# A two-layer graph attention block: the gate's product with c in three passes of fp32r parts, under another timetable

## The chip, the cores and the metric

The kernel runs on one core of one Trainium2 chip. The metric is the device time of a whole execution in microseconds (us), over all 16 graphs.

## What is computed

The reference, cut to what matters (a = 0.2, masked entries are dropped from each softmax):

```python
# layer 0, then layer norm of x + L0(x)
h  = x @ W_fc.T
s  = leaky_relu(h @ a1 + (h @ a2).T)            # 512 x 512 per graph
x1 = layernorm(x + elu(softmax(where(adj, s)) @ x))
# layer 1, 8 heads of 32
q, k, v = x1 @ Wq.T, x1 @ Wk.T, x1 @ Wv.T
c    = softmax(where(adj, q @ k.T / sqrt(32))) @ v
gate = sigmoid(concat([c, x1]) @ Wg.T + bg)
out  = layernorm(x1 + gate * x1 + (1 - gate) * c)
```

x is 16 graphs x 512 nodes x 256 features, adj 16 x 512 x 512, all in fp32 or int32.

## The kernel before

The 16 graphs go through one software pipeline. One graph's scores are 32 units (8 heads x 4 tiles of 128 rows). For each unit TensorE makes a 128x512 tile of scores (`scores`, L414), VectorE adds the mask and takes the extremum (`mask_scores`, L715), ScalarE takes the exponent with its sum (`exponent`, L958), TensorE turns the tile by four transposes (`turn_probs`, L425), and VectorE or ScalarE copies it out (`copy_turned`, L705 and L949; `BY_VECTOR` lists VectorE's units). Scores and turned tiles have two PSUM banks each, `ps_s` and `ps_t`; `ps_c` gathers the product with v (`attend_v`, L440); all else shares three banks, `misc`.

The order of the work on every engine is written out by hand as a timetable. Time is counted in ticks; a graph's units stand 4 ticks apart, and graph g + 1 is `PER` = 128 ticks behind graph g. Each table (`AT_...`) holds the ticks of one step relative to the first score of its graph, and `due` says which steps of which graphs fall on a tick. Every engine walks through all ticks and issues what falls on each, so a tick sets only the place in an engine's order; semaphores make it wait. So in one stretch of time graph g is at its scores, graph g - 1 at its gate and output, and g + 1 at layer 0 and its projections. `FIRST_...` and `LAST_...` are other tables for the first and last graphs.

Four products are in fp32r parts: q, k, v and the gate's product with x1. Each operand is split into hi, the value rounded to fp32r, and lo, the rest (`split_x1`, `split_weights`), and the product is hi hi + lo hi + hi lo (`split_mm`, L406). The gate's product with c (`gate_c`, L570) is one plain fp32 matmul for each of 2 output halves and 2 halves of c. c_t, its operand, is written by VectorE (`normalise`, L723). After it come tanh on ScalarE, the gating on VectorE and GpSimd (`gated`, `gate_parts`, `gate_sum`), the turn back (`turn_y`, L646), statistics, rstd on GpSimd (`norm_2`) and the output on ScalarE (`apply`, L966).

q and k are staged as hi and lo in `stage`, eight blocks of 512: ScalarE casts (`stage_hi`), VectorE subtracts (`stage_lo`). SP, the only queue of DMAs, packs them head by head into `qk_pack`, four DMAs a head (`pack_head`), and on the same queue stand the loads of x and adjacency (`load_x`, `load_adj`) and the store (`store`). A DMA whose semaphore isn't there yet holds all behind it. `keep_going` issues matmuls whose result nobody reads.

Of the kernel before, what the change touches and what calls it, by code (L numbers as in the profile page):

```python
# [12 lines left out]
P = 128  # L13
# [45 lines left out]
AT_STAGE_LO = (-30, -25, -9, -2)
AT_STATS_2 = (261, 261)  # L60
AT_APPLY = (266, 275)
AT_COPY_RECIP = (100, 153)
AT_COPY_Z = (-112, -111, -102, -95)
AT_EXP_Z = (-113, -113, -106, -103)
AT_SCALE_H = (-96, -96, -82, -81)
AT_EXP_H = (-94, -78)
AT_TANH = (203, 218)
AT_COPY_X1 = (-56, -50)
AT_STAGE_HI = (-33, -32, -16, -5)
AT_NORM_2 = (268,)  # L70
AT_GATE_SUM = (234,)
AT_ADD_F1 = (-143, -141, -127, -115)
AT_GATE_PARTS = (182,)
AT_NORM_1 = (-67, -58)
AT_MASK_FRONT = (-161,)
# [49 lines left out]
def two_layer_gat(nc, x, adj, w_fc, w_attn, wq_t, wk_t, wv_t, wg_t, bg, eye, out):  # L125
# [36 lines left out]
    with ExitStack() as ctx:  # L162
# [16 lines left out]
        stage = sb("stage", [P, 8, N], F32R)  # L179
        qk_pack = sb("qk_pack", [P, NH, 2, N], F32R)  # L180
# [105 lines left out]
        c_done = sem("c_done")  # L286
        gate_x_mm = sem("gate_x_mm")
# [38 lines left out]
        def _(sp):  # L326
# [844 lines left out]
```

## Time and profile before

| | |
|---|---|
| Runs of the kernel | 973.91 us median of 3 (973.62 to 974.55) |
| The profiled execution, its own time | 973.1 us |
| Its span, first to last instruction | 971.3 us, 21582 instructions |
| Granted TensorE clock, mean of the span | 0.995 |

Busy time is the union of an engine's instructions. A matmul's recorded duration contains its way through the array, so consecutive matmuls overlap in the records; what one costs its engine is read from the distance between starts, or from the chain of waits, which counts only what adds to the end. The same holds, less strongly, of VectorE and ScalarE. An fp32 matmul stands as two records (x2), an fp32r one as one. In a timeline the brackets at a row's end hold the idle time before it and who ended it.

### The profile page before, as it was taken

What the parts mean: (1) busy time and instruction counts of PE and PEld (TensorE: products, weight loads), DVE (VectorE), ACT (ScalarE), POOL (GpSimd) and SP (SyncE); (2) the same over time, 40 slices, a digit from 0 to 9 for tenths busy, and PEclk for the clock granted to TensorE, in tenths of its full rate; (3) what the DMA queues carried; (4) which work ended last, traced back from release to release, by engine and by line L of the source; (5) the groups of instructions that cost most, each with busy time, mean ns of one, the idle gap of its engine ahead of it and who ended that gap; (6) DMA issues with size and microseconds to landing.
All of it is one profiled execution on the core that took longest, in us unless ns stands there. A gap on an engine that the chain in (4) does not pass through costs nothing. (4 is left out here: it accounts for less than half of the span.)

```text
span 971.3 us, 21582 instructions
## 1 busy us (share of the span) xinstructions
PE 938.6 (97%) x7002; PEld 725.8 (75%) x7002; DVE 865.9 (89%) x2371; ACT 788.9 (81%) x1905; POOL 282.5 (29%) x308
## 2 busy tenths in 40 slices
PE   6799999999999999999999999999999999999996
PEld 5586877778787787877778787777878778787664
DVE  6699899899999989999998999989999998988864
ACT  2288888978888798888879888897888879888783
POOL 2212042232313323241242315223231432322112
PEclk9899999999999999999999999999999999999999
DMA  5172603636244363524536252463624435341511
GB/s 188 45 195 72 168 23 89 174 88 153 61 110 113 88 174 87 133 60 108 137 89 173 64 126 74 99 164 88 157 65 112 103 89 152 88 109 39 127 32 44
DMA packets 64077, 103.48 MB, mean 107 GB/s; under 512 B 9280, under 2 KB 27104, under 8 KB 63968
## 3 DMA queue, kind: packets, MB, share of 16 engines
q1 hardware_dynamic: 63968, 102.11, 42.3%
q8 instruction: 58, 0.95, 0.4%
q14 instruction: 51, 0.42, 0.1%
HBM read 26.58 MB, written 8.39 MB: 36 GB/s over the span
## 5 line engine op out<-in xcount | busy, mean ns | idle before, releaser
L958 ACT ACTIVATE probs<-ps_s,s_min 128x512 f32<-128x512 f32 x512 | 360.7, 704 | 114.2 <-DVE s_min L715 103.4
L715 DVE CUSTOM_DVE_ANT_0 ps_s<-ps_s,mask_add 128x512 f32<-128x512 f32 x512 | 354.3, 695 | 62.0 <-PE ps_s L414 59.9
L425 PE MATMUL ps_t<-ident,probs 128*128 128x128 f32 x2048 | 309.8, 274 | 2.3 <-DVE probs_t L705 0.5
L425 PEld LDWEIGHTS ps_t<-ident,probs 128*128 128x128 f32 x2048 | 247.3, 140 | 84.0 <-issue 36.7
L414 PE MATMUL ps_s<-qk_pack 128*128 128x512 f32 x512 | 254.5, 497 | 4.3 <-ACT probs L958 2.3
L949 ACT COPY probs_t<-ps_t 128x512 f32<-128x512 f32 x368 | 220.1, 598 | 0.3 <-PE ps_t L425 0.3
L414 PEld LDWEIGHTS ps_s<-qk_pack 128*128 128x128 f32 x512 | 96.5, 189 | 50.0 <-ACT probs L958 23.5
L528 PE MATMUL misc<-x_in,z_t 128*128 128x256 f32 x512 | 127.2, 382 | 2.3 <-ACT z_t L978 2.2
L440 PE MATMUL ps_c<-probs_t,v 128*32 128x256 f32 x2048 | 124.2, 382 | 0.0
L1107 POOL TENSOR_TENSOR diff<-x_t,c_t 128x1024 f32<-128x1024 f32 x15 | 35.7, 2382 | 250.2 <-DVE c_t L723 250.2
L958 ACT ACTIVATION_READ_ACCUMULATOR probs<-ps_s,s_min 128x1 f32 x512 | 107.8, 210 | 0.0
L528 PEld LDWEIGHTS misc<-x_in,z_t 128*128 128x128 f32 x512 | 91.7, 191 | 12.8 <-ACT z_t L978 2.9
L705 DVE COPY probs_t<-ps_t 128x512 f32<-128x512 f32 x144 | 98.5, 684 | 0.0
L1092 POOL TENSOR_SCALAR mask_add<-adj_in 128x1024 bf16<-128x1024 int32 x15 | 54.8, 3652 | 147.8 <-issue 145.6
L406 PE MATMUL misc<-x_hi,w_hi 128*128 128x512 f32 x190 | 93.6, 493 | 2.8 <-DVE x_lo L864 1.7
L440 PEld LDWEIGHTS ps_c<-probs_t,v 128*32 128x32 f32 x2048 | 59.7, 109 | 46.3 <-issue 12.9
L1081 POOL TENSOR_SCALAR z<-z,f 128x512 f32<-128x512 f32 x64 | 44.8, 704 | 141.7 <-DVE z_max L730 141.7
L406 PE MATMUL misc<-x_lo,w_hi 128*128 128x512 f32 x190 | 75.8, 399 | 0.0
L406 PE MATMUL misc<-x_hi,w_lo 128*128 128x512 f32 x190 | 74.9, 394 | 0.0
L715 DVE DVE_READ_ACCUMULATOR2_ANT s_min<- 128x1 f32 x512 | 72.2, 141 | 0.0
L570 PE MATMUL misc<-c_t,w_gc 128*128 128x512 f32 x124 | 63.7, 595 | 0.0
L986 ACT ACTIVATE z<-z,z_bias 128x512 f32<-128x512 f32 x64 | 47.1, 743 | 15.0 <-DVE z_bias L835 15.0
(107 smaller groups left out, 1415.1 us busy)
## 6 DMA issues: line engine op xcount, KB each, us to landing
qk_pack<-stage SPq DMA_DIRECT2D x512, 128.0 KB, 2.8
adj_in<-adj SPq DMA_DIRECT2D x16, 1024.0 KB, 7.2
x_in<-x SPq DMA_DIRECT2D x16, 512.0 KB, 4.0
out<-y_out SPq DMA_DIRECT2D x15, 512.0 KB, 3.2
out<-y_out SPq DMA_DIRECT2D x2, 256.0 KB, 2.3
probs_t<-wq_t SPq DMA_DIRECT2D x1, 256.0 KB, 5.9
probs_t<-wk_t SPq DMA_DIRECT2D x1, 256.0 KB, 6.1
probs_t<-wv_t SPq DMA_DIRECT2D x1, 256.0 KB, 6.2
```

Of the source, the lines that this page charges most:

```text
L406: last = mm(dst, a, c, start=start and n == 0, stop=stop and n == len(pairs) - 1)
L414: mm(ps_s[u % 2][:], qk_pack[:, h, 0, qt * P:qt * P + P], qk_pack[:, h, 1], start=True, stop=True).then_inc(s_mm, 1)
L425: last = turn(ps_t[u % 2][:, kt * P:kt * P + P], probs[:, u % 2, kt * P:kt * P + P], ident[:])
L440: last = mm(ps_c[j * DK:j * DK + DK, qh * 2 * P:qh * 2 * P + 2 * P], v[:, kt, h * DK:h * DK + DK], probs_t[:, qq % 2, j, kt], start=(kt == ...
L528: last = mm(agg_bank(g, t)[:, t % 2 * H:t % 2 * H + H], z_t[:, mt, t * P:t * P + P], x_in[:, g % 2, mt], start=(mt == 0), stop=(mt == NT - 1))
L570: last = mm(gate_bank(g, oh)[:], w_gc[:, kt, oh * P:oh * P + P], c_t[:, kt], start=False, stop=(kt == KT - 1))
L705: vec.tensor_copy(probs_t[:, qq % 2, j, :, r * P:r * P + P], ps_t[u % 2][:].rearrange("p (k q) -> p k q", k=NT)).then_inc(p_vector, 1)
L715: vec.tensor_tensor_reduce(ps_s[u % 2][:], ps_s[u % 2][:], mask_add[:, g % 2, qt], -SCALE, BIG, ALU.add, ALU.min, s_min[:, u:u + 1]).then_ ...
L949: nc.scalar.copy(probs_t[:, qq % 2, j, :, r * P:r * P + P], ps_t[u % 2][:].rearrange("p (k q) -> p k q", k=NT)).then_inc(p_scalar, 1)
L958: fun(probs[:, u % 2], ps_s[u % 2][:], ACT.Exp, bias=s_min[:, u:u + 1], scale=-1.0, accum_out=s_sum[:, h, qt:qt + 1]).then_inc(s_exp, 1)
L986: fun(z[:, t], z[:, t], ACT.Exp, bias=z_bias[:, t:t + 1], accum_out=z_sum[:, t:t + 1]).then_inc(z_exp, 1)
L1092: gp.tensor_scalar(mask_add[:, g % 2, 0:2], adj_in[:, 0:2], 0.0, MASKED, ALU.is_equal, ALU.mult).then_inc(mask_a, 1)
```

## The change

It does eight things.

- The gate's product with c becomes three fp32r passes over parts of c and of its weights (`gate_c`). The weights' half goes through `split_weights` as a fifth matrix, so `w_gc` is gone and `w_hi`, `w_lo` have five parts.
- c's parts are made new: `split_c_hi`, two casts a graph on ScalarE, and `split_c_lo`, two subtractions, the first half on GpSimd, the second on VectorE. They lie in the first four blocks of `stage`, so ScalarE waits for the next graph's scores of those heads (seven units) before it writes c_hi, and `stage_hi` waits for the gate product before it writes q again.
- `y_out` is no longer a tile of its own but lies in `th`, so `tanh` waits for the store of the graph before and no longer for `u_done`.
- `BY_VECTOR` has ten units instead of nine: one copy a graph moves from ScalarE to VectorE.
- On the queue heads 5 to 8 (numbered 4 to 7 in the code) come at ticks 6 to 24, right behind the first four, where they stood at 31 to 50; x and adjacency come after.
- At the start SP loads the second graph's x and the identity (for the transposes) ahead of the first adjacency, where both stood behind it.
- The fillers at the start: 5 no longer before f2's turn but after x1's turn, 17 for 16, and 23 for 14.
- All other tables have new ticks, and the banks of `misc` are dealt anew, with other waits for them.

```diff
-AT_LOAD_X = (-324,)
-AT_LOAD_ADJ = (-221,)
-AT_PACK = (-22, -16, -10, -4, 31, 38, 50, 44)
+AT_LOAD_X = (-320,)
+AT_LOAD_ADJ = (-182,)
+AT_PACK = (-18, -12, -6, 0, 6, 12, 18, 24)
...
-AT_PROJECT_V = (5, 6, 15, 16)
+AT_PROJECT_V = (0, 6, 12, 19)
...
-AT_GATE_C = (188, 201, 211, 218)
+AT_GATE_C = (192, 196, 206, 208)
...
+AT_C_HI = (162, 176)
+AT_C_LO = (175, 186)
...
-AT_RECIP = (92, 140)
-AT_RESIDUAL = (-88, -75)
+AT_RECIP = (75, 136)
+AT_RESIDUAL = (-86, -70)
...
-AT_NODE = (-280, -235, -226, -222)
+AT_NODE = (-294, -234, -229, -229)
...
-WEIGHTS_IN = -220
+WEIGHTS_IN = -181
-BY_VECTOR = (1, 2, 4, 6, 9, 16, 19, 20, 26)
+BY_VECTOR = (0, 1, 5, 6, 7, 10, 15, 19, 21, 22)
+C_LO_BY_POOL = (0,)
...
-BANK_AGG = (0, 2)
+BANK_AGG = (1, 2)
...
+LAST_C_HI = (114, 175)
+LAST_C_LO = (116, 176)
...
+        c_hi = stage[:, 0:2]
+        c_lo = stage[:, 2:4]
...
+        y_out = th[:].rearrange("p k (t i) -> p (k t) i", t=2)
...
-        y_out = sb("y_out", [P, NT, H])
-        w_hi = sb("w_hi", [P, 4, KT, H], F32R)
-        w_lo = sb("w_lo", [P, 4, KT, H], F32R)
-        w_gc = sb("w_gc", [P, KT, H])
+        w_hi = sb("w_hi", [P, 5, KT, H], F32R)
+        w_lo = sb("w_lo", [P, 5, KT, H], F32R)
...
-            keep_going(5)
...
-                pe.wait_ge(c_done, 2 * g + kt + 1)
-                last = mm(gate_bank(g, oh)[:], w_gc[:, kt, oh * P:oh * P + P], c_t[:, kt],
-                          start=False, stop=(kt == KT - 1))
+                pe.wait_ge(c_lo_done[kt], g + 1)
+                if g == 0 and n == 0:
+                    pe.wait_ge(w_lo_done, 5)
+                cols = slice(oh * P, oh * P + P)
+                pairs = [(w[:, 4, kt, cols], a[:, kt]) for w, a in ((w_hi, c_hi), (w_lo, c_hi), (w_hi, c_lo))]
...
+                if g == 0 and kt == 1:
+                    keep_going(5)
...
+            def split_c_lo(g, half):
+                dve.wait_ge(c_hi_done, 2 * g + half + 1)
+                vec.tensor_tensor(c_lo[:, half], c_t[:, half], c_hi[:, half].bitcast(F32), ALU.subtract).then_inc(c_lo_done[half], 1)
...
-                wait(act, u_done, g)
+                wait(act, stored, 16 * g)
...
+                if n == 0:
+                    wait(act, gate_mm, 2 * (g - 1))
...
+            def split_c_hi(g, half):
+                act.wait_ge(c_done, 2 * g + half + 1)
+
+                act.wait_ge(s_mm, U * min(g + 1, B - 1) + Q - 1)
+                nc.scalar.copy(c_hi[:, half], c_t[:, half]).then_inc(c_hi_done, 1)
...
+            def split_c_lo(g, half):
+                pool.wait_ge(c_hi_done, 2 * g + half + 1)
+                gp.tensor_tensor(c_lo[:, half], c_t[:, half], c_hi[:, half].bitcast(F32), ALU.subtract).then_inc(c_lo_done[half], 1)
```

The order as built shows it at three places. TensorE, where a graph's gate stands between the scores of the next (L570 is `gate_c` before, L589 and L604 the turn of x1); before:

```order
L425 MATMUL ps_t<-ident,probs 128x128 x4
L589 MATMUL misc<-ident,hx 128x128 x4
L570 MATMUL misc<-c_t,w_gc 128x512
L414 MATMUL ps_s<-qk_pack 128x512
L425 MATMUL ps_t<-ident,probs 128x128 x4
L414 MATMUL ps_s<-qk_pack 128x512
L425 MATMUL ps_t<-ident,probs 128x128 x4
L589 MATMUL misc<-ident,hx 128x128 x4
L570 MATMUL misc<-c_t,w_gc 128x512
L406 MATMUL misc<-x_hi,w_hi 128x512
L406 MATMUL misc<-x_hi,w_lo 128x512
L406 MATMUL misc<-x_lo,w_hi 128x512
```

and now (L415 is `split_mm`, `stage,w_hi` the parts of c; L423 the scores, L434 the turned probabilities):

```order
L434 MATMUL ps_t<-ident,probs 128x128 x4
L415 MATMUL misc<-stage,w_hi 128x512
L415 MATMUL misc<-stage,w_lo 128x512
L415 MATMUL misc<-stage,w_hi 128x512
L604 MATMUL misc<-ident,hx 128x128 x4
L423 MATMUL ps_s<-qk_pack 128x512
L434 MATMUL ps_t<-ident,probs 128x128 x4
L415 MATMUL misc<-stage,w_hi 128x512
L415 MATMUL misc<-stage,w_lo 128x512
L415 MATMUL misc<-stage,w_hi 128x512
```

Each fp32 row has become three fp32r rows, in the same kind of gap between units.

VectorE, from the scores' extremum (L715, then L729) over the second half of the residual (L819, then L837) to the statistics; before:

```order
L715 ISA ps_s,s_min<-ps_s,mask_add 128x512
L715 ISA s_min 128x1
L819 SCALAR_TENSOR_TENSOR hx<-hx,x_in 128x512
L826 SCALAR_TENSOR_TENSOR ey<-ey,hx 128x512
L715 ISA ps_s,s_min<-ps_s,mask_add 128x512
L715 ISA s_min 128x1
L715 ISA ps_s,s_min<-ps_s,mask_add 128x512
L715 ISA s_min 128x1
L846 BN_STATS stats<-ey 128x6 x2
L850 BN_AGGR mean_var<-stats 128x2 x2
```

and now:

```order
L729 ISA ps_s,s_min<-ps_s,mask_add 128x512
L729 ISA s_min 128x1
L729 ISA ps_s,s_min<-ps_s,mask_add 128x512
L729 ISA s_min 128x1
L837 SCALAR_TENSOR_TENSOR hx<-hx,x_in 128x512
L775 TENSOR_TENSOR stage<-c_t,stage 128x512
L844 SCALAR_TENSOR_TENSOR ey<-ey,hx 128x512
L729 ISA ps_s,s_min<-ps_s,mask_add 128x512
L729 ISA s_min 128x1
L864 BN_STATS stats<-ey 128x6 x2
L868 BN_AGGR mean_var<-stats 128x2 x2
```

The subtraction `stage<-c_t,stage` has come between residual and elu sum (L826, then L844), and all three stand one unit later than the residual did.

SP, in the middle of the program, from the end of head 4's parts (L356, then L366) on; before:

```order
L356 DMA qk_pack<-stage 32x2x512 x3
L356 DMA qk_pack<-stage 32x1024
L356 DMA qk_pack<-stage 32x2x512
L362 DMA out<-y_out 128x4x256
L356 DMA qk_pack<-stage 32x2x512 x2
L356 DMA qk_pack<-stage 32x1024
L356 DMA qk_pack<-stage 32x2x512
L339 DMA adj_in<-adj 128x4x512
L356 DMA qk_pack<-stage 32x2x512 x2
L356 DMA qk_pack<-stage 32x1024
L356 DMA qk_pack<-stage 32x2x512 x3
```

and now, over the same rows' numbers:

```order
L366 DMA qk_pack<-stage 32x2x512 x3
L366 DMA qk_pack<-stage 32x1024
L366 DMA qk_pack<-stage 32x2x512 x3
L366 DMA qk_pack<-stage 32x1024
L366 DMA qk_pack<-stage 32x2x512
L372 DMA out<-th 128x4x256
L343 DMA x_in<-x 128x4x256
L349 DMA adj_in<-adj 128x4x512
L366 DMA qk_pack<-stage 32x2x512 x2
```

The adjacency stood between head 5's parts and the rest; now store, x and adjacency (L372, L343, L349) follow each other behind the eighth head.

## Rows read from the trace of the kernel before

**Rows 1.** The page: engines' shares, and the costliest VectorE group with its waits.

```profile
PE 938.6 (97%) x7002; PEld 725.8 (75%) x7002; DVE 865.9 (89%) x2371; ACT 788.9 (81%) x1905; POOL 282.5 (29%) x308
...
L715 DVE CUSTOM_DVE_ANT_0 ps_s<-ps_s,mask_add 128x512 f32<-128x512 f32 x512 | 354.3, 695 | 62.0 <-PE ps_s L414 59.9
```

**Rows 2.** Windows: stretch, length, busy PE, PEld, DVE, ACT, POOL, clock, DMA share, GB/s.

```profile
467.00:524.56 57.56, 57.15 (x434) 44.32 (x433) 53.53 (x148) 49.19 (x120) 18.04 (x19) 1.00 0.46 111
...
0.00:64.00 64.00, 48.25 (x257) 40.63 (x258) 46.73 (x138) 25.01 (x58) 13.88 (x20) 0.95 0.50 143
```

**Rows 3.** Timeline: start, duration, what. ScalarE at the output, TensorE at v.

```profile
507.97 1.02 ACT L966 ACTIVATE y_out<-misc,mean_rstd,rstd 128x256 f32<-128x256 f32 x2 [0.79 <-POOL mean_rstd L1072]
...
509.05 0.39 PE L406 MATMUL misc<-w_hi,x_hi 128*128 128x256 f32 x1 [0.35 <-ACT y_out L966]
```

**Rows 4.** The chain that ended last: start, length, what.

```profile
875.91 0.86 PE misc L570 x2
877.44 0.70 PE misc L406 x3
```

**Rows 5.** Groups of instructions (busy, mean ns), then VectorE's timeline.

```profile
L1023 ACT CAST stage<-misc 128x512 fp32r<-128x512 f32 x64 | 37.1, 579 | 8.1 <-PE misc L406 8.1
...
L1098 POOL TENSOR_TENSOR diff<-x_t,c_t 128x512 f32<-128x512 f32 x2 | 2.5, 1270 | 4.2 <-DVE c_t L723 4.2
...
467.00 0.69 DVE L723 TENSOR_TENSOR c_t<-ps_c,recip_b 128x512 f32<-128x512 f32 x1
467.60 0.68 DVE L705 COPY probs_t<-ps_t 128x512 f32<-128x512 f32 x1
```

**Rows 6.** Timelines of GpSimd and VectorE, and x_in's readers (ns min/median/max).

```profile
470.23 1.05 POOL L1109 TENSOR_SCALAR summ<-c_t 128x1024 f32<-128x1024 f32 x1
...
470.74 1.08 DVE L819 SCALAR_TENSOR_TENSOR hx<-hx,x_in 128x512 f32<-128x512 f32 x1
...
L819 DVE SCALAR_TENSOR_TENSOR hx<-hx,x_in x31: 691/694/1093, 28.6 to 872.9; 128x512 f32<-128x512 f32 x31
...
490.25 2.38 POOL L1077 TENSOR_TENSOR summ<-summ,diff 128x1024 f32<-128x1024 f32 x1
...
491.90 1.00 DVE L783 CUSTOM_DVE_ANT_0 unused<-x_in,wf 128x256 bf16<-128x256 f32 x1
...
492.84 0.41 DVE L783 CUSTOM_DVE_ANT_0 unused<-x_in,wf 128x256 bf16<-128x256 f32 x1
```

**Rows 7.** SP's timeline, and the page's DMA issues (KB each, us to landing).

```profile
491.40 10.36 SPq L356 DMA_DIRECT2D qk_pack<-stage  x16
...
qk_pack<-stage SPq DMA_DIRECT2D x512, 128.0 KB, 2.8
adj_in<-adj SPq DMA_DIRECT2D x16, 1024.0 KB, 7.2
x_in<-x SPq DMA_DIRECT2D x16, 512.0 KB, 4.0
```

**Rows 8.** Timeline of the start, all engines.

```profile
9.23 0.69 DVE L770 TENSOR_SCALAR mask_add<-adj_in 128x1024 bf16<-128x1024 int32 x1 [0.57 <-DMA adj_in<-adj]
9.45 2.50 PE L399 MATMUL ps_t<-ident 128*128 128x128 f32 x10 [4.50 <-DMA ident<-eye]
...
12.85 0.69 DVE L730 CUSTOM_DVE_ANT_0 z<-misc,mask_add 128x512 f32<-128x512 f32 x1 [2.32 <-PE misc L451]
...
26.76 0.84 ACT L997 ACTIVATE hx<-misc,z_rec 128x256 f32<-128x256 f32 x2 [3.37 <-DVE z_rec L841]
...
41.31 0.63 PE L406 MATMUL misc<-x_hi,w_lo 128*128 128x512 f32 x1
...
42.76 0.40 PE L406 MATMUL misc<-x_lo,w_hi 128*128 128x512 f32 x1
```

**Rows 9.** The tail: VectorE's last c_t (timeline), and the last gate products (chain).

```profile
957.43 0.69 DVE L723 TENSOR_TENSOR c_t<-ps_c,recip_b 128x512 f32<-128x512 f32 x1 [3.15 <-PE ps_c L440]
...
959.30 1.72 PE ps_s L570 x4
```

More of the change, by code:

```diff
@@ L59 @@
[L59 to L75, printed above, removed]
-AT_MASK_BACK = (-132,)
@@ new lines @@
+AT_TURN_X1 = (-55, -49)
+AT_PROJECT_QK = (-42, -37, -33, -25, -16, -13, -12, -5)
+AT_TURN_Y = (253, 262)
+AT_NORMALISE = (112, 174)
+AT_C_HI = (162, 176)
+AT_C_LO = (175, 186)
+AT_MASK_Z = (-145, -137, -130, -125)
+AT_LEAKY = (-141, -115, -110, -107)
+AT_COPY_V = (16, 21)
+AT_GATED = (228,)
+AT_NODE = (-294, -234, -229, -229)
+AT_RECIP = (75, 136)
+AT_RESIDUAL = (-86, -70)
+AT_ELU = (-83, -69)
+AT_BIAS = (-118,)
+AT_Z_RECIP = (-99,)
+AT_STATS_1 = (-80, -65)
+AT_SPLIT_X1 = (-51, -48)
+AT_STAGE_LO = (-24, -22, -10, -4)
@@ new lines @@
+AT_STATS_2 = (262, 262)
+AT_APPLY = (265, 267)
+AT_COPY_RECIP = (98, 158)
+AT_COPY_Z = (-115, -109, -104, -90)
+AT_EXP_Z = (-118, -116, -112, -107)
+AT_SCALE_H = (-100, -98, -79, -79)
+AT_EXP_H = (-93, -77)
+AT_TANH = (198, 215)
+AT_COPY_X1 = (-58, -52)
+AT_STAGE_HI = (-27, -26, -16, -8)
+AT_NORM_2 = (269,)
+AT_GATE_SUM = (235,)
+AT_ADD_F1 = (-142, -134, -126, -123)
+AT_GATE_PARTS = (185,)
+AT_NORM_1 = (-65, -56)
+AT_MASK_FRONT = (-160,)
+AT_MASK_BACK = (-132,)
+AT_X1_FRONT = (-62,)
+AT_X1_BACK = (-60,)
@@ L286, in two_layer_gat @@
         c_done = sem("c_done")
+        c_hi_done = sem("c_hi_done")
+        c_lo_done = [sem(f"c_lo_done{k}") for k in range(2)]
         gate_x_mm = sem("gate_x_mm")
@@ L448, in turn_f2 @@
                     pe.wait_ge(wf_done, 1)
-                wait(pe, x1_copied, 2 * (g - 1) + 2)
+                if g >= 2:
+                    wait(pe, rec_copied, 2 * (g - 2) + 1)
+                else:
+                    wait(pe, h_done, 4 * (g - 1) + 2)
                 for t in range(NT):
@@ L509, in turn_z @@
                         wait(pe, z_masked, 4 * g + 4)
+                if t == 1:
+                    wait(pe, v_done, 2 * (g - 1) + 1)
+                if t == 2:
+                    wait(pe, v_done, 2 * (g - 1) + 2)
                 if t == 3:
-                    wait(pe, z_copied, 4 * g + 3)
+                    if g >= 2:
+                        wait(pe, rec_copied, 2 * (g - 2) + 2)
+                    else:
+                        wait(pe, z_copied, 4 * g + 2)
                 for mt in range(NT):
@@ L522, in aggregate @@
                 if n == 4:
[L523 to L526 removed]
+                    wait(pe, z_copied, 4 * g + 3)
                 for mt in (2 * part, 2 * part + 1):
@@ L558, in gate_x @@
                         else:
-                            wait(pe, rec_copied, 2 * g + 2)
+                            if g + 1 < B:
+                                wait(pe, v_done, 2 * (g + 1) + 2)
+                            else:
+                                wait(pe, applied, 4 * (g - 1) + 2)
                 cols = slice(oh * P, oh * P + P)
@@ L931, in _ @@
                     stage_lo(g, n)
+                for g, half in due(AT_C_LO, tick, B, [(B - 1, LAST_C_LO)]):
+                    if half not in C_LO_BY_POOL:
+                        split_c_lo(g, half)
                 for g, n in due(AT_STATS_2, tick, B, [(B - 2, LAST_BUT_ONE_STATS_2)]):
@@ L1052, in _ @@
                     stage_hi(g, n)
+                for g, half in due(AT_C_HI, tick, B, [(B - 1, LAST_C_HI)]):
+                    split_c_hi(g, half)
         @block.gpsimd
@@ L1139, in _ @@
                     x1_rows(g)
+                for g, half in due(AT_C_LO, tick, B, [(B - 1, LAST_C_LO)]):
+                    if half in C_LO_BY_POOL:
+                        split_c_lo(g, half)
 def kernel(**inputs):
```

102 lines of the change are left out of this document (37 added, 65 removed).

## The prediction

> **What bounds the kernel now.** I read the page's shares first [rows 1]: TensorE 97%, VectorE 89%, ScalarE 81%, GpSimd 29%. An average says little of a software pipeline, so next came stretches of exactly one graph, cut where the second half of c_t is written: 57.56 us [rows 2], and within 0.03 of it for all graphs from the second to the twelfth. In one such period TensorE is busy 57.15 us of 57.56, VectorE 53.53, ScalarE 49.19, GpSimd 18.04. The chain that ended last (in the page) runs nearly wholly over TensorE. So whatever leaves TensorE in the steady state should shorten the period, until VectorE, 3.6 us behind, takes over. TensorE isn't purely at work either: there are places where it waits for others. The plainest is after the output's layer norm: ScalarE waits 0.79 us for GpSimd's mean_rstd, and TensorE's projection of v then waits 0.35 us for the bank that ScalarE empties [rows 3].
>
> **The gate's product with c.** Before, one product 128x128 by 128x512 in fp32 stands in the trace as two instructions, and takes 0.86 us in the chain; three passes of fp32r parts, as the gate's product with x already does them, take 0.70 us [rows 4]. The 0.16 us is gained 4 times a graph: 0.64 us. Fifteen graphs lie before the last one's end: 15 x 0.64 = **-9.6 us**. The last graph's own products are counted with the tail. Nothing else on TensorE changes in number but the fillers at the start.
>
> **The parts of c.** ScalarE gets two casts a graph; the nearest row is its cast to stage, 0.579 us, and the one copy of turned probabilities that goes from it to VectorE takes 0.60 us away [rows 5]. ScalarE's net is +0.56 us in 57.56, on an engine idle for 8 us: nothing, covered by that idleness. If the cover were gone, it costs 0.56 x 15 = 8 us. VectorE gets one subtraction and one copy a graph. Their durations are 0.69 and 0.68, but consecutive operations of this size begin 0.60 us apart [rows 5], so it's +1.2 us of its time. GpSimd gets one subtraction, 1.27 us by the row of that very shape [rows 5], on an engine idle two thirds of the time. The subtraction's result is wanted much later by tick numbers (GpSimd at 175, VectorE at 186, TensorE at 192 and 196, a tick being 0.45 us): covered by over 4 us.
>
> **What VectorE may get back.** Two of its operations in each period are long only while GpSimd runs beside them. The residual takes 1.08 us (0.69 at its shortest) while GpSimd makes summ, and the first node term 1.00 under the gate's sum, the next 0.41 [rows 6]. Together 0.39 + 0.59 = 1.0 us. The new timetable moves these: the residual's second half from tick 53 to 58 and GpSimd's parts from 54 to 57, and the first node term from 104 to 90, ahead of the sum at 106. Bounds for the net of VectorE: +2.5 a graph (nothing back, and the new GpSimd operation holds a VectorE one for its whole 1.27) to +0.2. I take zero exposed: at +1.2 VectorE would be at 54.7 us of 56.9, still behind TensorE.
>
> These rows agree with a rule of the Trainium skill ("SBUF — State Buffer", section "Who interferes with whom"): a VectorE instruction with two SBUF inputs, or in a 2-port mode, and a GpSimd instruction reading SBUF exclude each other for a whole instruction. That rule speaks against the change: both subtractions c - c_hi have two SBUF inputs, and GpSimd's reads SBUF. By the rule alone the sum would lose up to 1.27 us a graph more; it's part of the slower rival below.
>
> **The queue.** Before, SP issued heads 1 to 4, then the store, head 5, the adjacency, and the rest of heads 5 to 8. Issue alone takes 0.65 us a DMA, 16 in 10.36 us, and a part lands 2.8 us after its issue [rows 7]. Now all 32 go in one run, then store, x and adjacency. Head 1's scores stand at tick 0, the first parts are ready 22 ticks ahead instead of 25: 10 us, against 4 x 0.65 us of issue and 2.8 us of landing. Head 5 is wanted at tick 64, and is issued near tick 0: early. The store comes after 32 issues instead of behind ScalarE's output, near where it is now. x and adjacency now wait for the residual at tick 58; the adjacency needs 7.2 us to land and is wanted at 96, 17 us later, behind x (4.0 us) [rows 7]: 6 us of cover, without which GpSimd's mask is late. I cost the queue at nothing. y_out now lies in th, so tanh waits for the store of the graph before, some 40 ticks earlier: nothing, save perhaps in the tail.
>
> **The start.** x of the second graph and the identity go ahead of the first adjacency, whose mask now begins at 9.23 us [rows 8]; 0.5 MB more ahead of it costs between nothing and half of a whole adjacency's 7.2 us, and I take 1.5. But the first masked z begins at 12.85 us, since TensorE first waits for the identity until 9.45, then runs 5 fillers for about 2.5 us, and only then turns f2 [rows 8]. Without the fillers and with the identity earlier, f2 is ready by about 10, so the adjacency sets it: 9.2 + 1.5 + two masks (1.2) = 11.9: -0.9. VectorE has a fifth weight to split (0.45 + 0.6), and its chain to z_rec is what ScalarE waits 3.37 us for: +1.05. Later 5 fillers stand between the turned x1 and the first projections, of which some nine matmuls took 0.63 us each against 0.40 a little later [rows 8], in the first 64 us, whose granted clock is 0.95 where a later period has 1.00 [rows 2, 8]: up to -2.0, I take -1.1. Start: **-1.0 us**, bounds -2.8 and +3.
>
> **The tail.** After the last c_t at 957.43 only the gate is left [rows 9]. A cast (0.5) and a subtraction (0.6) with their hand-overs (0.2) come between it and the products, and three of the four products follow at 0.16 less each: 1.3 - 0.5 = **+0.8 us**; bounds +0.3 and +2.5 (tanh waiting for the store of the graph before).
>
> **Sum.** The profiled execution took 973.1 us, 0.8 below the median of the runs, 973.91. 973.1 - 9.6 + 0 - 1.0 + 0.8 = 963.3; against the median it is 964.1. I say **964 us**.
>
> **Rivals.**
> (A) The waits go too: the 0.35 us behind the layer norm [rows 3] and a third of the 1.0 us in which GpSimd holds VectorE [rows 6] reach TensorE as well, 0.7 us a graph. 964 - 15 x 0.7 = 953.5. For it: the overlaps with GpSimd end, and in ticks 8 to 24 the projections of v are spread out (0, 6, 12, 19 instead of 5, 6, 15, 16). Against: the chain turn_y, statistics, rstd, output is as tight as before.
> (B) Slower: VectorE's added work lands on the scores' chain. A score's path is TensorE, VectorE, ScalarE, TensorE with two banks, and TensorE waits as soon as VectorE is behind by two units. If all of the 1.2 us shows, each period gains 1.2 - 0.64 = 0.56 us: 15 x 0.56 - 1.0 + 0.8 + 973.9 = 982. It decides as soon as more than 0.64 of the 1.2 us is exposed. For it: VectorE is at 93% and three two-input operations (residual, subtraction, elu) now stand in a row beside GpSimd's parts. Against: VectorE itself waits 59.9 us in all for the scores [rows 1], 3.7 a graph.
> (C) TensorE's saving only becomes waiting, because the chain of the scores sets the period: 973.9 - 0.2 = 974, the same. For it: the same 59.9 us show that VectorE and TensorE wait on each other. Against: TensorE's 57.15 of 57.56 busy [rows 2].
> That the change doesn't do what it says is excluded: three fp32r matmuls stand in the order for each fp32 one.
>
> **Chances.** Forecast 0.56, A 0.16, C 0.08, B 0.20. A difference under about 0.2% (1.9 us) can't be told from none here. So faster 0.72, same 0.08, slower 0.20. The range goes from just under A to the middle between C and B, 952 to 978, which leaves some 0.1 below it and 0.1 above.
>
> **What would show it.** The period should be near 56.9 us, with TensorE still above 98% and VectorE near 53.5; VectorE's residual and first node term near 0.69 and 0.41. Three passes at 0.70 us a product. First masked z near 12 us, first projections at full clock. Last c_t to end of products: 4.4 us instead of 3.6. I'm wrong if the period is at or above 57.6; if TensorE then waits for VectorE's minima or exponents, it's B, and if its idle time is spread, C.

## The result, and the profile after

The changed kernel takes 945.61 us (median of 4 runs, 944.18 to 946.47), the kernel before on the same chip 973.86 (973.62 to 974.55): ratio 0.9712, 95% interval 0.97 to 0.9725. The prediction was 964 us with a range of 952 to 978: the sign was right, the gain of 28 us nearly three times the 10 us forecast, and the time lies outside the range. Two executions further on, one of `fourth_pass` (3301.83 us) and one of `new_gate_new_copies` (1201.44 us at a mean granted clock of 0.766, where the other three have 0.972 to 0.975), are left out of the times given here.

The page, shares and the costliest VectorE group, to be held against [rows 1]:

```profile
PE 913.7 (97%) x7086; PEld 738.7 (78%) x7086; DVE 850.3 (90%) x2405; ACT 792.9 (84%) x1921; POOL 301.2 (32%) x324
...
L729 DVE CUSTOM_DVE_ANT_0 ps_s<-ps_s,mask_add 128x512 f32<-128x512 f32 x512 | 354.1, 695 | 60.0 <-PE ps_s L423 57.5
```

Windows, one graph between two writes of c_t's second half, and the start (columns as in [rows 2]):

```profile
481.01:536.46 55.45, 55.45 (x438) 45.20 (x436) 52.06 (x150) 49.39 (x121) 19.17 (x21) 1.00 0.45 115
0.00:64.00 64.00, 47.77 (x280) 40.58 (x281) 48.73 (x145) 26.33 (x62) 13.72 (x20) 1.00 0.50 137
```

The period fell from 57.56 to 55.46 us, where 56.9 was forecast. TensorE has lost its last idle time (57.15 of 57.56 busy before, 55.45 of 55.45 now). **VectorE is 1.5 us less busy a graph, though it has a subtraction and a copy more**; the prediction names 53.5, and 54.7 where it counts nothing back. Its long operations are gone from the steady periods (one elu sum, at 71.8 us, still takes 0.93). Tiles and lines (ns min/median/max, first to last start), for [rows 6]:

```profile
L837 DVE SCALAR_TENSOR_TENSOR hx<-hx,x_in x31: 686/691/696, 29.0 to 846.9; 128x512 f32<-128x512 f32 x31
L801 DVE CUSTOM_DVE_ANT_0 unused<-x_in,wf x128: 410/421/425, 5.7 to 779.4; 128x256 bf16<-128x256 f32 x128
L813 DVE COPY s_wide<-s_rec x32: 426/426/628, 78.3 to 923.5; 128x512 f32<-128x512 f32 x32
```

The third line is one that the prediction hadn't looked at. `s_wide` is the copy that spreads the reciprocals ahead of their turn (`AT_RECIP`). It runs twice a graph, and in the kernel before both were held: one while GpSimd makes the mask, the other, less, while it makes z. Timelines of the kernel before, GpSimd's and VectorE's:

```profile
486.50 3.65 POOL L1092 TENSOR_SCALAR mask_add<-adj_in 128x1024 bf16<-128x1024 int32 x1 [10.48 <-issue]
...
486.70 1.12 DVE L795 COPY s_wide<-s_rec 128x512 f32<-128x512 f32 x1
...
507.92 0.69 POOL L1081 TENSOR_SCALAR z<-z,f 128x512 f32<-128x512 f32 x1
...
508.29 0.60 DVE L795 COPY s_wide<-s_rec 128x512 f32<-128x512 f32 x1
```

So four of VectorE's operations were held in a period: 0.39 + 0.59 + 0.69 + 0.17 = 1.84 us, where I had 1.0. With 1.2 us of new work that makes VectorE 0.64 us less busy; what makes up the rest of the 1.5 isn't shown. ("Held" means here that the operation is longer than at other times while GpSimd works beside it.)

The output's place [rows 3], now ScalarE's timeline:

```profile
492.93 1.02 ACT L987 ACTIVATE th<-misc,mean_rstd,rstd 128x256 f32<-128x256 f32 x2 [0.45 <-POOL mean_rstd L1104]
```

ScalarE waits 0.45 us there, not 0.79, and TensorE's wait behind it (4.5 us in all before, 13 times) has gone from the waits. The new GpSimd subtraction and the queue [rows 5, 7], from the page (groups, then DMA issues):

```profile
L1129 POOL TENSOR_TENSOR stage<-c_t,stage 128x512 fp32r<-128x512 f32 x16 | 20.5, 1282 | 204.3 <-ACT stage L1053 204.3
...
qk_pack<-stage SPq DMA_DIRECT2D x512, 128.0 KB, 2.3
adj_in<-adj SPq DMA_DIRECT2D x16, 1024.0 KB, 6.5
```

The subtraction takes what the row of its shape promised (1.27), and a packing DMA lands in 2.3 instead of 2.8 us.

The whole span splits at two points that stand at the same tick in both kernels, the first and the last write of c_t's second half. Before, they lie at 121.61 and 957.43 of 971.3 us; now at 121.67 and 927.11 of 942.4.

| part of the span | before | after | difference | sum's term |
|---|---|---|---|---|
| start, to the first | 121.61 | 121.67 | +0.1 | -1.0 |
| 15 graphs between | 835.82 | 805.44 | -30.4 | -9.6 |
| tail, from the last | 13.9 | 15.3 | +1.4 | +0.8 |

The start, timeline of VectorE and then of TensorE's first projections (for [rows 8]):

```profile
11.36 0.69 DVE L788 TENSOR_SCALAR mask_add<-adj_in 128x1024 bf16<-128x1024 int32 x1 [2.10 <-DMA adj_in<-adj]
11.97 0.69 DVE L793 TENSOR_SCALAR mask_add<-adj_in 128x1024 bf16<-128x1024 int32 x1
12.80 0.69 DVE L744 CUSTOM_DVE_ANT_0 z<-misc,mask_add 128x512 f32<-128x512 f32 x1
...
39.59 0.39 PE L415 MATMUL misc<-x_hi,w_lo 128*128 128x512 f32 x1
39.81 0.40 PE L415 MATMUL misc<-x_lo,w_hi 128*128 128x512 f32 x1
```

The first masked z begins at 12.80, as before (12.85), not at 11.9. The adjacency came 2.1 us later instead of my 1.5, so its masks end only when the old chain would have. The first projections do run at full clock: starts 0.22 us apart, durations 0.39 to 0.40, granted clock 1.00 over the first 64 us where it was 0.95. This execution is the fastest of the four, with a mean clock of 0.998 where the others have 0.994 or 0.995 and spans of 943.8 to 944.7 us, so its start need not be typical. Two later runs with the same start (`fourth_pass`, `two_passes`) have the first 32 us at 0.95, the next 32 at 1.00, and the first of these writes of c_t at 121.27 and 121.70.

The tail, from the chain that ended last (for [rows 9]):

```profile
927.11 0.70 DVE c_t L737
...
927.84 0.63 ACT stage L1053
...
928.49 1.22 DVE stage L775
...
929.75 0.96 PE misc L415 x3
930.72 1.38 PE ps_s L415 x6
```

From c_t to the last product's end it is 932.10 - 927.11 = 5.0 us, where 3.6 was and 4.4 was forecast. The difference is the subtraction, which takes 1.22 us and not 0.6, while GpSimd makes its own difference of the gate, 1.26 us long, beside it from 927.89 on. Six passes in 1.38 us confirm 0.69 us a product [rows 4], 0.23 a pass.

### The profile page after: what moved, and what is told of

Read it like the earlier page. It is cut to its first block, busy times and chain, and to the rows that moved or that the text cites. A ratio compares the mean times of both kernels' runs of the same rounds, so it can differ in the third digit from the quotient of the medians.

```text
span 942.4 us, 21833 instructions
## 1 busy us (share of the span) xinstructions
PE 913.7 (97%) x7086; PEld 738.7 (78%) x7086; DVE 850.3 (90%) x2405; ACT 792.9 (84%) x1921; POOL 301.2 (32%) x324
## 4 chain that ended last, share of the span: by engine, by line
PE 88%; DVE 1%; ACT 0%; issue 0%; POOL 0%; ACTq 0%; POOLq 0%
PE ps_t L434 22%; PE misc L415 22%; PE ps_s L423 13%; PE ps_c L449 12%; PE misc L540 10%; PE misc L528 3%; PE misc L660 1%; PE misc L488 1%; PE misc L604 1%; PE misc L463 1%; ACT probs L979 0%; PE ps_s L415 0%; PE ps_t L409 0%; DVE ps_s L729 0%; DVE stage L775 0%
## 5 line engine op out<-in xcount | busy, mean ns | idle before, releaser
L729 DVE CUSTOM_DVE_ANT_0 ps_s<-ps_s,mask_add 128x512 f32<-128x512 f32 x512 | 354.1, 695 | 60.0 <-PE ps_s L423 57.5
L434 PE MATMUL ps_t<-ident,probs 128*128 128x128 f32 x2048 | 307.2, 272 | 1.7 <-ACT probs_t L970 1.1
L434 PEld LDWEIGHTS ps_t<-ident,probs 128*128 128x128 f32 x2048 | 251.3, 140 | 59.2 <-issue 11.5
L423 PE MATMUL ps_s<-qk_pack 128*128 128x512 f32 x512 | 232.3, 454 | 3.2 <-ACT probs L979 1.6
L970 ACT COPY probs_t<-ps_t 128x512 f32<-128x512 f32 x352 | 207.6, 590 | 0.3 <-PE ps_t L434 0.3
L423 PEld LDWEIGHTS ps_s<-qk_pack 128*128 128x128 f32 x512 | 96.5, 189 | 37.7 <-issue 19.3
L719 DVE COPY probs_t<-ps_t 128x512 f32<-128x512 f32 x160 | 109.2, 682 | 0.0
L979 ACT ACTIVATION_READ_ACCUMULATOR probs<-ps_s,s_min 128x1 f32 x512 | 104.9, 205 | 0.0
L415 PE MATMUL misc<-x_hi,w_hi 128*128 128x512 f32 x190 | 88.7, 467 | 1.1 <-DVE stage L887 1.1
L1129 POOL TENSOR_TENSOR stage<-c_t,stage 128x512 fp32r<-128x512 f32 x16 | 20.5, 1282 | 204.3 <-ACT stage L1053 204.3
L415 PE MATMUL misc<-x_lo,w_hi 128*128 128x512 f32 x190 | 75.0, 395 | 0.0
L415 PE MATMUL misc<-x_hi,w_lo 128*128 128x512 f32 x190 | 74.4, 392 | 0.0
L729 DVE DVE_READ_ACCUMULATOR2_ANT s_min<- 128x1 f32 x512 | 72.8, 142 | 0.0
L1007 ACT ACTIVATE z<-z,z_bias 128x512 f32<-128x512 f32 x64 | 46.5, 726 | 15.3 <-DVE z_bias L853 14.9
L415 PE MATMUL misc<-stage,w_hi 128*128 128x512 f32 x124 | 54.2, 437 | 1.8 <-DVE stage L775 1.8
```

The lines of the kernel that those rows point to most:

```text
L415: last = mm(dst, a, c, start=start and n == 0, stop=stop and n == len(pairs) - 1)
L423: mm(ps_s[u % 2][:], qk_pack[:, h, 0, qt * P:qt * P + P], qk_pack[:, h, 1], start=True, stop=True).then_inc(s_mm, 1)
L434: last = turn(ps_t[u % 2][:, kt * P:kt * P + P], probs[:, u % 2, kt * P:kt * P + P], ident[:])
L719: vec.tensor_copy(probs_t[:, qq % 2, j, :, r * P:r * P + P], ps_t[u % 2][:].rearrange("p (k q) -> p k q", k=NT)).then_inc(p_vector, 1)
L729: vec.tensor_tensor_reduce(ps_s[u % 2][:], ps_s[u % 2][:], mask_add[:, g % 2, qt], -SCALE, BIG, ALU.add, ALU.min, s_min[:, u:u + 1]).then_ ...
L970: nc.scalar.copy(probs_t[:, qq % 2, j, :, r * P:r * P + P], ps_t[u % 2][:].rearrange("p (k q) -> p k q", k=NT)).then_inc(p_scalar, 1)
```

## Experiments: the gate or the timetable

"Period" is the median distance between writes of c_t's second half, a number that neither start nor tail touches. Theory at the outset: the timetable does most of it, by taking VectorE's operations out from under GpSimd's and by evening out the waits. The rival: the three passes free more than their 0.16 us each.

**The new gate under the old timetable.** All ticks, banks and lists are those of before, the gate is new, c's parts stand at the new ticks. From the changed kernel to this run, cut:

```diff
-AT_GATE_C = (192, 196, 206, 208)
+AT_GATE_C = (188, 201, 211, 218)
...
 AT_C_HI = (162, 176)
 AT_C_LO = (175, 186)
...
-BY_VECTOR = (0, 1, 5, 6, 7, 10, 15, 19, 21, 22)
+BY_VECTOR = (1, 2, 4, 6, 9, 16, 19, 20, 26)
```

> The kernel before with the new gate alone: three fp32r passes, c's parts in stage, y_out in th, a fifth split weight; every old tick and bank kept. Theory 1 (the products give their 0.16 us each, the timetable gives the rest): TensorE's work falls by 0.64 us a graph, and what VectorE gets in addition (0.6 us a graph) shows at most in part: 962 to 970 us, a period of 56.9 to 57.4. Rival 2 (the three passes give most of the 28 us, more than their length says, since an fp32 product holds up more than itself): 950 us or less. Rival 3 (without the new ticks the added work on VectorE and ScalarE eats it all): 973 us or more.

979.9 us, ratio 1.0064 (1.005 to 1.0077), period 57.82: **0.25 longer than before**. The change to the gate alone makes the kernel slower. Theory 1 is missed by 10 us; rival 3 holds.

**The old gate under the new timetable.**

```diff
-                pe.wait_ge(c_lo_done[kt], g + 1)
...
-                last = split_mm(gate_bank(g, oh)[:], pairs, start=False, stop=(kt == KT - 1))
+                pe.wait_ge(c_done, 2 * g + kt + 1)
+                last = mm(gate_bank(g, oh)[:], w_gc[:, kt, oh * P:oh * P + P], c_t[:, kt],
+                          start=False, stop=(kt == KT - 1))
```

> The changed kernel with the gate's product with c back to one fp32 matmul: no parts of c are made; ticks, banks, queue order and copies stay new. Theory 1: 945.6 + 60 x 0.16 = 955 us, less about 1 us in the tail, period 56.1. Rival 2: 965 us or more. Rival 3 (the parts cost as much as the passes save, the timetable is all): 946 us or less.

952.58 us, ratio 0.9783 (0.977 to 0.9796), period 56.13. The timetable, with all else of the change but the gate, takes 1.44 us a period, and the gate, on top of it, 0.66. Split at the same two points, this run's 15 graphs take 815.46 us: 20.4 less than before by the tables, and 10.0 less again by the gate, against -9.6 in the sum. The start is 120.74, 0.9 us less than with the gate and its fifth weight (1.05 in the sum), but starts of runs with the same tables lie up to 0.4 apart. A window of this run:

```profile
457.49:513.62 56.13, 56.13 (x434) 44.43 (x433) 51.87 (x150) 48.54 (x119) 17.68 (x19) 1.00 0.45 114
```

TensorE has the same 434 records as in [rows 2], with the same gate, and no idle time, yet they fill 56.13 us here and 57.15 there. So at least 1.0 us of TensorE's busy time before was not work that had to be there.

**What a pass is worth.** One pass more (lo lo), and one less, which leaves c_hi w_lo out of the computation:

```diff
-... for w, a in ((w_hi, c_hi), (w_lo, c_hi), (w_hi, c_lo))]
+... for w, a in ((w_hi, c_hi), (w_lo, c_hi), (w_hi, c_lo), (w_lo, c_lo))]
```

> The changed kernel with a fourth pass (lo times lo) in each gate product with c: 4 x 0.23 us more TensorE work a graph. If TensorE alone sets the period: 945.6 + 64 x 0.23 = 960 us. If the chain of the scores or VectorE sets it, the pass hides in waits: under 952 us.

> The changed kernel with the weights' lo part left out of the gate's product with c (two passes; this leaves out part of the computation): 4 x 0.23 us less TensorE work a graph. If TensorE alone sets the period: 945.6 - 14.7 = 931 us. If VectorE and the scores' chain are already about as long: 938 us or more.

Four passes: 959.8 us, period 56.37, +0.90 for 4 x 0.23 us: TensorE's time comes through whole. Two passes: 938.52 us, period 55.11, -0.36 of the 0.92 that went. So in the changed kernel TensorE sets the period, and some 0.4 us below it stands another bound. Here is the window of the two-pass run; TensorE is no longer busy throughout, VectorE at 52.0 is not full either:

```profile
457.65:512.76 55.11, 54.94 (x436) 44.22 (x432) 51.99 (x150) 49.21 (x121) 19.15 (x21) 1.00 0.45 116
```

## Experiments: what in the timetable

**Four tables back.** Reciprocals' copy, residual, elu sum and node terms return to their old ticks, all else as changed:

```diff
-AT_NODE = (-294, -234, -229, -229)
-AT_RECIP = (75, 136)
-AT_RESIDUAL = (-86, -70)
-AT_ELU = (-83, -69)
+AT_NODE = (-280, -235, -226, -222)
+AT_RECIP = (92, 140)
+AT_RESIDUAL = (-88, -75)
+AT_ELU = (-87, -74)
```

> The changed kernel with VectorE's reciprocals, residual, elu sum and node terms at their old ticks, nothing else. Theory 1 (the timetable gains by taking two-input and copying operations of VectorE out from under GpSimd's long ones): the long rows come back (wide copy 1.1, residual 1.08, node term 1.0), VectorE's busy time rises by 1 us or more a period, and at least half of the timetable's 1.4 to 2.3 us a period is lost: 956 us or more. Rival (the holds lie in VectorE's slack, the order on TensorE is what gained): under 949 us.

1002.15 us, ratio 1.0298 (1.0279 to 1.0317), period 59.62: +4.15, nearly four times what the same tables save in the kernel before (next run). A timeline of VectorE in that run, long rows only, and GpSimd's beside them:

```profile
503.72 1.12 DVE L813 COPY s_wide<-s_rec 128x512 f32<-128x512 f32 x1
...
508.93 2.21 DVE L801 CUSTOM_DVE_ANT_0 unused<-x_in,wf 128x256 bf16<-128x256 f32 x1
...
503.53 3.65 POOL L1124 TENSOR_SCALAR mask_add<-adj_in 128x1024 bf16<-128x1024 int32 x1 [9.89 <-issue]
508.48 2.37 POOL L1109 TENSOR_TENSOR summ<-summ,diff 128x1024 f32<-128x1024 f32 x1 [1.30 <-DVE diff L762]
```

A node term that takes 0.42 us alone begins under GpSimd's sum and ends 0.29 after it, 2.21 us in all. The residual, which theory 1 also expected at 1.08, stays at 0.69: held are the copy and the node term, by 2.5 us a period.

**The same four tables new in the kernel before**, the edit above the other way round.

> The kernel before with only those four tables new. Theory 1: the long rows are gone and the period falls by 0.7 us or more: under 963 us. Rival: within 3 us of 973.7.

966.2 us, ratio 0.9929 (0.9915 to 0.9944), period 56.50: -1.07. Its window shows TensorE full and VectorE 1.8 us lighter than in [rows 2], without any work removed:

```profile
467.00:523.50 56.50, 56.50 (x435) 44.34 (x433) 51.70 (x148) 48.81 (x119) 17.43 (x19) 1.00 0.47 114
```

So these tables make up 1.07 of the 1.44 us, if moved together. TensorE's wait behind the output, which rival A named beside the holds, is gone here too, though the output's ticks are the old ones. The time fell by only 7.5 us (theory 1 had said 963 or less), where 15 x 1.07 is 16: the start is 5.9 us longer (first second-half c_t at 127.55 instead of 121.61). Moved alone (next), the node terms lengthen it by 4.5 us, residual and elu sum by 4.1, the copy by 0.9.

**One table each in the kernel before.**

> The kernel before with only the node terms' ticks new. The one hold of 0.59 us a period goes: if a hold counts by its length, 973.7 - 3 to - 8 = 966 to 971 us. Rival: within 2 us of 973.7.

> The kernel before with only the reciprocals' ticks new (75 and 136 for 92 and 140). The wide copy under the mask (1.12 for 0.43 to 0.60 us) goes: 967 to 971 us. Rival: within 2 us of 973.7.

> The kernel before with only residual's and elu sum's ticks new. The hold of 0.39 us goes: 969 to 972 us. Rival: within 2 us of 973.7, or slower, since the rows of x1 come later.

| moved in the kernel before | us | ratio (95%) | period, difference | VectorE held in a period, us (1.84 before) |
|---|---|---|---|---|
| node terms | 974.04 | 1.0003 (0.9994 to 1.0012) | -0.30 | 1.25 |
| reciprocals' copy | 968.62 | 0.9946 (0.993 to 0.9961) | -0.43 | 1.65 |
| residual and elu sum | 979.31 | 1.0057 (1.0044 to 1.0071) | +0.20 | 1.45 |
| all four | 966.2 | 0.9929 (0.9915 to 0.9944) | -1.07 | 0 |

The parts add up to -0.53, not -1.07, and the periods don't follow the held time. With residual and elu sum moved, the residual takes 0.69 us in the steady state, a hold of 0.39 us is gone, and the period is longer. With the copy moved, both its holds are gone, but the first node term takes 1.67 us instead of 1.00 (timelines, GpSimd's and VectorE's):

```profile
431.48 2.38 POOL L1077 TENSOR_TENSOR summ<-summ,diff 128x1024 f32<-128x1024 f32 x1
...
432.47 1.67 DVE L783 CUSTOM_DVE_ANT_0 unused<-x_in,wf 128x256 bf16<-128x256 f32 x1
```

Every one of these moves also changes what stands before what on VectorE, and no run takes a hold away without moving the operation. So that the four tables are worth 1.07 is shown; how much of it is the held time and how much the new places is not.

**One table back in the changed kernel.**

```diff
-AT_RECIP = (75, 136)
+AT_RECIP = (92, 136)
```

> The changed kernel with only the first entry of the reciprocals' copy back at its old tick, 92 instead of 75. In the kernel before, the move of this table alone was worth 0.43 us a period. Theory (a held VectorE copy costs about as much wherever the rest of the timetable stands): s_wide's longest rows come back to 900 to 1130 ns, and the period rises by 0.3 to 0.6 us, 950 to 955 us. Rival (the new timetable has less slack, so that one hold costs more than it did before; all four tables together cost 4.15 us there against 1.07 before): over 0.8 us a period, 958 us or more. Third (the copy at tick 92 meets no GpSimd operation in the new timetable): within 0.15 us, s_wide at 427 ns throughout.

963.28 us, ratio 0.9897 (0.9881 to 0.9914), period 56.65: +1.18, so the rival (over 0.8) holds. It is nearly three times the 0.43 that moving both entries of this table gave in the kernel before. The timeline shows what waits, from GpSimd's mask to ScalarE's exponent:

```profile
483.03 3.65 POOL L1124 TENSOR_SCALAR mask_add<-adj_in 128x1024 bf16<-128x1024 int32 x1 [9.93 <-issue]
...
483.22 1.12 DVE L813 COPY s_wide<-s_rec 128x512 f32<-128x512 f32 x1
...
484.27 0.68 DVE L719 COPY probs_t<-ps_t 128x512 f32<-128x512 f32 x1
484.40 0.66 PE L488 MATMUL misc<-ident,s_wide 128*128 128x128 f32 x4 [0.61 <-DVE s_wide L813]
...
485.64 0.69 ACT L979 ACTIVATE probs<-ps_s,s_min 128x512 f32<-128x512 f32 x1 [1.96 <-DVE s_min L729]
```

Beside the mask the copy takes 1.12 us instead of 0.43. TensorE stands 0.61 us waiting for it, since the turn of the reciprocals is at tick 99 now, 7 behind the copy, and was at 102, 10 behind. And the scores' extremum, queued behind this copy and the next, keeps ScalarE 1.96 us. The edit thus brings back a hold and a shorter distance; the two weren't run apart.

**Projections back, queue back.**

```diff
-AT_PROJECT_V = (0, 6, 12, 19)
+AT_PROJECT_V = (5, 6, 15, 16)
```

```diff
-AT_LOAD_ADJ = (-182,)
-AT_PACK = (-18, -12, -6, 0, 6, 12, 18, 24)
+AT_LOAD_ADJ = (-221,)
+AT_PACK = (-22, -16, -10, -4, 31, 38, 50, 44)
```

> The changed kernel with the four projections of v at the old ticks 5, 6, 15, 16 in place of 0, 6, 12, 19. If spreading TensorE's work is what the timetable gains: 952 us or more. If not: within 3 us of 945.6.

> The changed kernel with the parts of heads 5 to 8 and the adjacency's load at their old ticks on the queue. If the queue's order matters to the end: 949 us or more. If it is covered, as the prediction had it: within 2 us of 945.6.

Projections: 950.62 us (0.9771, 0.9754 to 0.9788), period 55.85, +0.38, between the two expectations. Queue: 946.7 us (0.973, 0.9712 to 0.9748), period 55.49, +0.02: these two tables of the queue are worth nothing in a period, as the sum had it. The start of the profiled execution is 2.1 us longer (123.77), the median of the times 1.1.

**Projections together with the four tables in the kernel before.**

> The kernel before with VectorE's four tables new and the projections of v at 0, 6, 12, 19. If these five tables are the timetable's gain: a period of 56.1 to 56.2 us as new_times_old_gate (56.13). If the other tables count: near 56.5 us.

975.36 us (1.002, 1.0011 to 1.0029), period 57.13, near neither of the two expectations. Spread projections cost 0.63 us a period there, and are worth 0.38 in the changed kernel. A theory in which each table has its own price falls with this run.

**The list of copies.** The new ten units with the new gate under the old ticks, and the old nine in the changed kernel. The lists share three units, so thirteen change hands, one net. The second edit:

```diff
-BY_VECTOR = (0, 1, 5, 6, 7, 10, 15, 19, 21, 22)
+BY_VECTOR = (1, 2, 4, 6, 9, 16, 19, 20, 26)
```

> The old timetable with the new gate and the new BY_VECTOR (ten copies on VectorE, nine before). If it's ScalarE's added 1.2 us that lengthened the period, taking one copy of 0.6 us off it brings it under 57.5 us. If it's VectorE's added work: 58.0 us or more.

> The changed kernel with the old list of copied units, nine on VectorE instead of ten, so that one copy a graph goes back to ScalarE; nothing else differs. Theory (the list of copies is part of the timetable and fits the new ticks only): the period rises by 0.2 to 0.6 us over 55.47, and the time to 949 to 955 us. Rival (VectorE is next behind TensorE, at 52.1 of 55.5 us busy, and one copy less of 0.68 us frees it): the period falls by up to 0.3 us, the time to 941 to 945 us. Second rival (covered either way): within 0.1 us, 944 to 947 us.

The first gave 1082.39 us (ratio 1.1119, 1.11 to 1.1137), a loss so far beyond both expectations that it doesn't tell VectorE's added work from ScalarE's; nothing is read from its trace here. The second gave 1052.84 us, ratio 1.0818 (1.0799 to 1.0836), with steady periods of 62.1 us at a granted clock of 1.00 and 63.8 at 0.97 in turn: a loss of 107 us where all three expectations stayed under 10. The waits of that run (us in total, times, longest):

```profile
ACT probs L979 <- DVE s_min L729: 168.0, 193, 3.2
DVE ps_s L729 <- PE ps_s L423: 152.8, 186, 3.3
PE ps_t L434 <- ACT probs_t L970: 65.2, 68, 2.0
```

and the same waits in the changed kernel:

```profile
ACT probs L979 <- DVE s_min L729: 88.5, 161, 2.5
DVE ps_s L729 <- PE ps_s L423: 57.5, 126, 1.2
...
PE ps_t L434 <- ACT probs_t L970: 1.1, 3, 0.6
```

TensorE's turn waits 65 us for ScalarE to empty the bank, 1 us in the changed kernel, although ScalarE has only one copy more in a period (50.2 of 63.8 us busy). No operation of VectorE is held in these periods. So the list isn't a matter of balance alone: it says beside which other work each copy stands, and of the two lists each was far slower under the other's ticks. Which unit does it wasn't tried.

## Experiments: the parts of c

**The parts made, and not used, under the old timetable**; the product stays fp32 and only waits for them.

> The old timetable; the parts of c are made by ScalarE, GpSimd and VectorE as in old_times_new_gate, but the product stays one fp32 matmul, which waits for them. If making the parts is what costs under the old ticks and the three passes still give their length, the period is 57.82 + 0.64 = 58.4 us or more. If the passes themselves gained nothing there (TensorE waits anyway), it is 57.8 to 58.0.

985.02 us (1.0116, 1.0099 to 1.0133), period 58.20: making the parts (and waiting for them) costs 0.63 us a period, and the passes then give back 0.38 (58.20 to 57.82); 58.20 lies between the two expectations. The elu sum, in both of these runs:

```profile
L839 DVE SCALAR_TENSOR_TENSOR ey<-ey,hx x31: 691/693/1661, 29.1 to 884.0; 128x512 f32<-128x512 f32 x31
```

1661 ns at its longest, once in every period, and 694 in the kernel before: it begins beside the subtraction that GpSimd now makes, 1.27 us long.

**Four tables new, with the new gate, other ticks old.**

> The old timetable with the new gate (as old_times_new_gate, 979.9 us) and with the four tables of VectorE (reciprocals, residual, elu sum, node terms) new. Theory 1: once VectorE isn't held by GpSimd, the gate's 0.64 us a graph comes through: 966.2 - 8 = 956 to 960 us, period near 55.9. Rival (the old timetable's other places keep the gate's gain from showing): 964 us or more.

980.33 us (1.0066, 1.0053 to 1.0078), period 57.25. Elu sum, residual and node terms are at 693, 694 and 426 ns at most, and still the new gate costs 57.25 - 56.50 = 0.75 us. The rival holds. A hold of these operations is therefore not what makes the parts cost time in the old timetable, or not alone; what does stays open.

**Both subtractions on GpSimd in the changed kernel.**

```diff
-C_LO_BY_POOL = (0,)
+C_LO_BY_POOL = (0, 1)
```

> The changed kernel with both subtractions c - c_hi on GpSimd, none on VectorE. If VectorE's 0.6 us is hidden behind TensorE and nothing is held: 945 to 946 us. If GpSimd's second subtraction of 1.27 us, which by the Trainium skill (SBUF — State Buffer, section Who interferes with whom) excludes a VectorE operation with two SBUF inputs, meets the residual or the elu sum: those rows lengthen and it takes 948 us or more.

953.17 us (0.979, 0.9776 to 0.9805), period 55.95: +0.48, though VectorE has one operation less. Timelines, GpSimd's and VectorE's:

```profile
518.71 1.60 POOL L1129 TENSOR_TENSOR stage<-c_t,stage 128x512 fp32r<-128x512 f32 x1
...
519.20 1.66 DVE L844 SCALAR_TENSOR_TENSOR ey<-ey,hx 128x512 f32<-128x512 f32 x1
```

Both are long at once: the subtraction takes 1.60 us instead of 1.28, the elu sum 1.66 instead of 0.69. VectorE gave away 0.69 us and lost 0.97. The Trainium skill ("SBUF — State Buffer", section "Who interferes with whom") has the rule that a VectorE instruction with two SBUF inputs contends with a GpSimd instruction that reads SBUF; this trace agrees, as the elu sum has two such inputs and the subtraction reads SBUF. The rows of `s_wide` above, a copy with one SBUF input, fall under its other half, the 2-port modes, if that copy runs in one, which no row shows.

The rule doesn't fit all rows of this case. In the changed kernel VectorE's gating (`diff`, from `th` and `diff`) has two SBUF inputs and stands, in thirteen graphs, wholly inside GpSimd's mask, which reads SBUF (timelines, GpSimd's and VectorE's):

```profile
528.69 3.65 POOL L1124 TENSOR_SCALAR mask_add<-adj_in 128x1024 bf16<-128x1024 int32 x1 [9.92 <-issue]
...
530.86 1.22 DVE L762 SCALAR_TENSOR_TENSOR diff<-th,diff 128x1024 f32<-128x1024 f32 x1
```

It takes 1.22 us there and 1.22 in the two graphs without a mask beside it, while the copy beside the same mask took 1.12 us instead of 0.43. The measurement decides: which pairs of operations lengthen each other has to be read from rows.

## Why the prediction was wrong

- **The gate's products, -9.6 us: held** in the changed kernel, -10.0 over 15 graphs, 0.66 a period, 0.69 us a product. It is no property of the gate: under the old timetable the same edit costs 0.25.
- **The parts of c at nothing: true only in the new timetable.** The sum called them covered by idle engines. In the old one making them costs 0.63 us a period, half of the 1.2 us that rival B put on the path, and after the passes +0.25 is left, the sign that B had. Idle time of an engine is not cover; the places where the operations stand decide.
- **"I take zero exposed" for what VectorE gets back, and nothing for all other ticks: the step that failed.** The sum counted VectorE as 3.6 us behind TensorE, so that its time could not show, and TensorE's 57.15 busy us of 57.56 as work, which left new ticks 0.4 us to gain. The tables alone gave 1.44 us a period, 20.4 us in all, 1.07 of it with the four tables around the held operations; the same products then took TensorE 56.13 us. How a late VectorE reaches TensorE is seen in one run, with the copy back at its old tick: the extremum queued behind it is late, through it the exponent, and TensorE itself waits 0.61 us for the copy. That held time is the measure of it is not shown: the single tables don't follow it. Rival A named the holds and the wait behind the output and priced them at 0.7 together, half of what the tables gave. I had also found two of the four held operations: `s_wide` was missed, and moving it alone gave 0.43.
- The other 0.37 us (56.50 to 56.13) is what the remaining ticks, banks and lists do together. The spread projections alone cost 0.63 on that base, where the changed kernel gains 0.38 by them, so it isn't assigned.
- **Rival C** ("TensorE's saving becomes waiting") is excluded in the changed kernel by the fourth pass, whose 0.92 us show as 0.90, and partly true just below: of the pass that was left out only 0.36 came through.
- **The queue at nothing: held** in a period (+0.02). **The start, -1.0: wrong, +0.1**: the adjacency came 2.1 later where I took 1.5, and the masked z began at 12.80, not 11.9. **The tail, +0.8: mis-sized**, +1.4, the 0.6 being the last subtraction, 1.22 us long beside GpSimd's difference.
- The tests named beforehand did what they should: residual and node term at 0.69 and 0.42 came as forecast, and with the period at 55.46 and VectorE at 52.06 they pointed to the failed step at once.

## What to carry to other kernels

In a software pipeline whose order is written by hand, look for operations that are long now and short at other times, and list all of them with what runs beside them. Don't take the idle time of the held engine for cover, nor the busy time of the full one for work. Neither bounds what a new order can give. A new order can't be priced table by table: moving the reciprocals' copy gave 0.43 us a period in one timetable, and half of that move taken back cost 1.18 in the other; spreading the projections cost 0.63 or gave 0.38, so a change that brings its own timetable needs a wide range. And a faster product can lose as long as its preparation hasn't found its place: here the same one cost 0.25 us a period or gave 0.66.

## What the runs showed of the hardware

- Beside GpSimd's mask (3.65 us) a VectorE copy takes 1.12 us instead of 0.43, beside its sum (2.37 us) a node term 1.00 to 2.21 instead of 0.42, beside its subtraction an elu sum 1.66 instead of 0.69. The held operation didn't always last to GpSimd's end: beside the mask it ended 2.3 us before. And the gating of two SBUF inputs isn't held by that mask at all (1.22 us with it and without).
- The list of copied units, in which thirteen of 32 change hands and one copy of 0.6 us net, was worth 107 us in the changed kernel. The busy time of VectorE (52.2 us) and ScalarE (50.2 us) in a period hardly differs from the changed kernel's (52.1 and 49.4); what differs are the waits, and in some periods the granted clock (0.97).
- TensorE's busy time can hold more than its work: the same 434 records of a period filled 57.15 us in the kernel before and 56.13 under the new timetable, both at a granted clock of 1.00.
